# Convolution tiles in another order, and variances from transposes with summing squares

## The chip, the cores and the metric

The kernel runs on one core of one Trainium2 chip. The metric is the device time of one execution in microseconds; below 2407.17 us is the median of three runs of the kernel before (2405.49 to 2408.21).

## The reference, cut to what matters

An audio tower: four strided convolutions with a normalisation over the channels after each, a small network that pools the frames, then an attention layer and a layer of small feed-forward heads. The change touches the convolutions 1 to 3.

```python
def _conv(x, w, b, stride, pad):
    x = jnp.pad(x, ((0, 0), (0, 0), (pad, pad)), mode='reflect')
    ...  # convolution along the length, plus bias
def _cnorm(x, g, b):                       # x: (64, 128 channels, length)
    m = jnp.mean(x, axis=1, keepdims=True)
    v = jnp.var(x, axis=1, keepdims=True, ddof=1)
    return (x - m) * jax.lax.rsqrt(v + EPS) * g[None, :, None] + b[None, :, None]
h = relu(_cnorm(_conv(x, conv0_w, conv0_b, 5, 3), n0_w, n0_b))   # 10 taps, 2048 long
h = relu(_cnorm(_conv(h, conv1_w, conv1_b, 4, 2), n1_w, n1_b))   #  8 taps,  512 long
h = relu(_cnorm(_conv(h, conv2_w, conv2_b, 2, 1), n2_w, n2_b))   #  4 taps,  256 long
h = relu(_cnorm(_conv(h, conv3_w, conv3_b, 2, 1), n3_w, n3_b))   #  4 taps,  128 long
...  # pooling network, attention, feed-forward heads
```

## The kernel before

`conv_phase` (line 118) does the four convolutions, and other functions the rest after it. The 64 sequences go in 16 groups of 4. Channels lie on the 128 partitions, positions along the free dimension. Each operand of convolutions 1 to 3 is split into a high and a low half in the fp32r format, and three products of halves are summed, so a tile of 512 positions costs 3 x 8 = 24 matmuls of 512 columns in convolution 1 (a long tile) and 3 x 4 = 12 in convolutions 2 and 3 (a short tile). The means are taken out by weights that were centred beforehand.

A group has seven tiles, one in each slot: four of convolution 1 (`c1`, parts 0 to 3, one sequence each), two of `c2` (two sequences each) and one of `c3`. The list `TILES` (line 195) sets their order; `c2` part 1 and `c3` are those of the group before. The first layer runs in sets, one set (96 small matmuls in four banks, in 24 instructions a set as the profile counts them) at the head of each slot with a long tile, for the long tile that comes next. Each engine's programme is written out by hand, slot by slot, and runs in order; semaphores join them. The 14 groups in the middle run in a loop, two groups a round.

What is done to a tile number n after its last matmul, with the names and lines used below:

- ScalarE `square` (line 520): the square of the result with its bias, from PSUM.
- TensorE `var` (line 415): four matmuls of 128x128 squares by a column, which give each position's variance on the partitions.
- VectorE `centre` (line 629): result plus bias into `y`, which frees the bank.
- ScalarE `deviation` (line 526, `Sqrt`), VectorE `inverse` (line 624, reciprocal), TensorE `spread` (line 424): four transposes that lay the reciprocals along the free dimension in the bank `pr`.
- VectorE `normalise` (line 638), ScalarE `relu` (line 533) for the high half, VectorE `finish` (lines 650 and 653) for the low half; for `c3` line 647 writes the features instead.
- GpSimd `edges` (lines 324 to 327): four copies that add the reflected edges, without which the next layer's tile cannot start.

The first layer's set is taken out of PSUM by `take0`, a quarter at a time: ScalarE (line 514) the high half, VectorE (line 618) the low half, GpSimd `edges0` (lines 310 to 315) the edges. In a long slot ScalarE does `take0` of two quarters, `deviation`, `take0` of the other two, the relu of the tile before, then `square`. The statistics of the first layer's input, two groups ahead, are three small steps of TensorE at the ends of slots: `stat_z` (line 372), `stat_v` (line 381), `stat_t` (line 392); `split` (lines 335 and 338) on GpSimd follows at the group's end.

In a long slot `var` of the tile before stands before the first matmul and `spread` before the tenth; in a short slot before the sixth and after the last:

```python
total = len(PASSES) * taps[kind]
var_at, spread_at = (0, 9) if s else (5, 12)
tile(i, u, t, kind, part, var_at, spread_at)
```

Of the kernel before, what the change touches and what calls it, by code (L numbers as in the profile page):

```python
# [7 lines left out]
F32 = mybir.dt.float32  # L8
# [20 lines left out]
G = 4  # L29
# [88 lines left out]
def conv_phase(nc, sem, d, wts, feat, spare):  # L118
# [4 lines left out]
    with ExitStack() as ph:  # L123
# [25 lines left out]
        vcol = tmp("vcol", [P, 1])  # L149
# [14 lines left out]
        NT = BANK // P  # L164
        sd = tmp("sd", [P, NT])
# [4 lines left out]
        pv = ph.enter_context(nc.psum_tensor("pv", [P, NT], F32))  # L170
# [16 lines left out]
        s_tile, s_y, s_sq, s_var = sem("s_tile"), sem("s_y"), sem("s_sq"), sem("s_var")  # L187
# [7 lines left out]
        TILES = [("c1", 0), ("c2", 1), ("c1", 1), ("c3", 0), ("c1", 2), ("c2", 0), ("c1", 3)]  # L195
# [11 lines left out]
        def n_of(i, t):  # L207

            if isinstance(i, int) and i == 0:
                return {0: 1, 2: 2, 4: 3, 5: 4, 6: 5}[t]  # L210
            if isinstance(i, int) and i == NGRP:
                return SLOTS * NGRP - 1 + t
            return i * SLOTS + (t - 1)

        def n12_of(i, t):

            if isinstance(i, int) and i == 0:
                return n_of(i, t)
            if isinstance(i, int) and i == NGRP:
                return (SLOTS - 1) * NGRP  # L220
            return i * (SLOTS - 1) + (t - (1 if t >= 3 else 0))
# [6 lines left out]
        def prev(i, t):  # L228

            at = [x[0] for x in slots(i)].index(t)  # L230
            if at > 0:
                return (i,) + slots(i)[at - 1]
            if isinstance(i, int) and i == 0:
                return None
            return (i - 1, SLOTS - 1) + TILES[-1]

# [66 lines left out]
        @block.gpsimd  # L303
        def _(pool):
            def edges0(m, buf):

                pool.wait_ge(s_a0free, (m + 1) * NQ)
                mark(pool, s_poolmark)
                h, e = h0[buf], R0 - PAD1
                pool.tensor_copy(h[:, :, 0:PAD1, 1:M], h[:, :, e - PAD1:e, 0:M - 1]).then_inc(s_halo0, 1)  # L310
                pool.tensor_copy(h[:, :, e:R0, 0:M - 1], h[:, :, PAD1:2 * PAD1, 1:M]).then_inc(s_halo0, 1)
                for to, at in ((0, 4), (1, 3)):
                    pool.tensor_copy(h[:, :, to, 0:1], h[:, :, at, 0:1]).then_inc(s_halo0, 1)
                for to, at in ((e, e - 2), (e + 1, e - 3)):
                    pool.tensor_copy(h[:, :, to, M - 1:M], h[:, :, at, M - 1:M]).then_inc(s_halo0, 1)

            def edges(i, t, kind, part):
                pool.wait_ge(s_lo, n12_of(i, t))
                mark(pool, s_poolmark)
                if kind == "c1":  # L320
                    v, e = h1[:, :, part, :, :].unsqueeze(2), R1_ - 1
                else:
                    v, e = h2[:, :, 2 * part:2 * part + 2, :, :], R2 - 1
                pool.tensor_copy(v[:, :, :, 0, 1:M], v[:, :, :, e - 1, 0:M - 1]).then_inc(s_halo, 1)  # L324
                pool.tensor_copy(v[:, :, :, e, 0:M - 1], v[:, :, :, 1, 1:M]).then_inc(s_halo, 1)
                pool.tensor_copy(v[:, :, :, 0, 0:1], v[:, :, :, 2, 0:1]).then_inc(s_halo, 1)
# [12 lines left out]

            def body(i, u):  # L340
                for t, kind, part in slots(i):
                    if set_at(i, t):
                        edges0(set_at(i, t)[0], set_at(i, t)[1])
                    before = prev(i, t)
                    if before and before[2] != "c3":
                        edges(*before)
                if ahead(i):
                    split(i + 2, u)
            for g in range(2):
                split(g, g)  # L350
            edges0(0, 0)
            iterations(pool, body)
            edges(*prev(NGRP, 0))
            edges(*prev(NGRP, 1))

        @block.tensor
        def _(pe):
# [51 lines left out]
            def var(n, b):  # L409

                pe.wait_ge(s_sq, n)
                if not isinstance(n, int) or n > 1:
                    pe.wait_ge(s_sd, n - 1)
                for x in range(NT):
                    m = pe.matmul(pv[:, x:x + 1], sq[b][:, x * P:(x + 1) * P], vcol[:, :], start=True, stop=True)  # L415
                m.then_inc(s_var, 1)
# [10 lines left out]
            def tile(i, u, t, kind, part, var_at=None, spread_at=None):  # L427
# [7 lines left out]
                elif kind == "c2":  # L435

                    pe.wait_ge(s_halo, (n12_of(i, 2) if part == 0 else n12_of(i - 1, 6)) * 4)
# [5 lines left out]
                for at in range(total):  # L443
                    if at == var_at and prev(i, t):
                        var(n - 1, 1 - b)
                    if at == spread_at and prev(i, t):
# [4 lines left out]
                if spread_at == total:  # L451
                    spread(n - 1)

            def body(i, u):
                for t, kind, part in slots(i):
                    s = set_at(i, t)
                    if s:
                        m, _, nxt = s
                        if nxt:
                            pe.wait_ge(s_split, i + 2)  # L460
                        if ahead(i) and part == 1:
                            pe.wait_ge(s_zused, i + 3)
                        if ahead(i) and part == 2:
                            pe.wait_ge(s_sdx, i + 3)
                        if ahead(i) and part == 3:
                            pe.wait_ge(s_xn, i + 3)
                        conv0(m, 1 - u if nxt else u, 0 if nxt else part + 1)
                    total = len(PASSES) * taps[kind]
                    var_at, spread_at = (0, 9) if s else (5, 12)
                    tile(i, u, t, kind, part, var_at, spread_at)  # L470
                    if ahead(i) and (kind, part) == ("c1", 0):
                        stat_z(i + 2, u, (i * G + 2) * NQ)
                    if ahead(i) and (kind, part) == ("c1", 1):
                        stat_v(i + 2, (i * G + 3) * NQ)
                    if ahead(i) and (kind, part) == ("c1", 2):
                        stat_t(i + 2, (i * G + 4) * NQ)
# [15 lines left out]
            var(n - 1, n % 2)  # L492
            spread(n - 1)
            tile(NGRP, 0, 0, "c2", 1)
            var(n, (n - 1) % 2)
            spread(n)
            tile(NGRP, 0, 1, "c3", 0)
            var(n + 1, n % 2)
# [3 lines left out]
        def _(act):  # L502
# [13 lines left out]
            def square(n, b, kind):  # L516
                act.wait_ge(s_tile, n)
                if not isinstance(n, int) or n > 2:
                    act.wait_ge(s_var, n - 2)
                act.activation(sq[b][:, :], pc[:, b, :], ACT.Square, bias=bc[:, BIAS[kind]:BIAS[kind] + 1]).then_inc(s_sq, 1)  # L520

            def deviation(n):
                act.wait_ge(s_var, n)
                if not isinstance(n, int) or n > 1:
                    act.wait_ge(s_rc, n - 1)
                act.activation(sd[:, :], pv[:, :], ACT.Sqrt, bias=epsc[:, 0:1]).then_inc(s_sd, 1)
# [9 lines left out]
            def body(i, u):  # L536
                for t, kind, part in slots(i):
                    n, b = n_of(i, t), bank_of(i, u, t)
                    before = prev(i, t)
                    if ahead(i) and first_after(i, t, 3):  # L540
# [19 lines left out]
            for t, kind, part in slots(NGRP):  # L560
                n, b = n_of(NGRP, t), bank_of(NGRP, 0, t)
                deviation(n - 1)
                relu(*prev(NGRP, t), n - 1, 1 - b)
                square(n, b, kind)
            deviation(n)

        @block.vector
        def _(dve):
# [8 lines left out]
            dve.memset(vcol[:, :], 1.0 / (C - 1))  # L577
# [48 lines left out]
            def centre(n, b, kind):  # L626

                dve.wait_ge(s_sq, n)
                dve.tensor_scalar(y[b][:, :], pc[:, b, :], bc[:, BIAS[kind]:BIAS[kind] + 1], None, ALU.add).then_inc(s_y, 1)  # L629

# [25 lines left out]
            def windows(i, u, t):  # L656
# [3 lines left out]
                if ahead(i) and first_after(i, t, 3):  # L660
                    inverse_x(i + 2)
                if ahead(i) and t == 5:
                    normalise_x(i + 2, u)

            def body(i, u):
                for t, kind, part in slots(i):
                    n, b = n_of(i, t), bank_of(i, u, t)
                    before = prev(i, t)
# [3 lines left out]
                    if before:  # L672
                        inverse(n - 1)
                    if set_at(i, t):
                        take0(set_at(i, t)[0], set_at(i, t)[1], range(2, NQ))
                    if kind != "c1":
                        centre(n, b, kind)
                    if before:
                        normalise(*before, n - 1, 1 - b)
                        finish(*before, n - 1, 1 - b)  # L680
                    if kind == "c1":
                        centre(n, b, kind)
# [25 lines left out]
            for t, kind, part in slots(NGRP):  # L708
                n, b = n_of(NGRP, t), bank_of(NGRP, 0, t)
                inverse(n - 1)  # L710
                normalise(*prev(NGRP, t), n - 1, 1 - b)
                finish(*prev(NGRP, t), n - 1, 1 - b)
                centre(n, b, kind)
# [1356 lines left out]
```

## Time and profile before

| | |
|---|---|
| median of three runs | 2407.17 us |
| profiled execution | 2407.08 us |
| its span | 2405.3 us |
| TensorE busy | 2152.8 us, 90% |
| VectorE, ScalarE, GpSimd busy | 1311.9, 925.6, 579.3 us |
| convolution matmuls (line 449) | 2112, 556.4 us busy |
| `var` matmuls (line 415) | 896, 112.8 us busy |

The convolution stage takes about the first 870 us of the span. A busy time sums the rows of an engine; rows of TensorE overlap, so what an instruction costs in its stream is read from start to start.

### The profile page before, as it was taken

Reading aid. Unit: us, or ns where it says so; the run is one execution under the profiler, and the core shown is the slowest. Engines: PE = TensorE matmul, PEld = TensorE weight load, DVE = VectorE, ACT = ScalarE, POOL = GpSimd, SP = SyncE. Lnnn points to the kernel's source line nnn. Section 1 sums busy time; section 2 is a strip of 40 time slices with the busy share of each in tenths; the row PEclk is TensorE's granted clock in tenths of the full one; section 3 lists DMA queues with packets and bytes.
Section 4 is the critical chain, followed back from the end, with each engine's and each line's share of the span. In section 5 each row is a group of like instructions: output and inputs, shape, how many; then the busy total and the mean of one; then the engine's idle time right before and its main releaser. Section 6 shows DMA issues by size and latency. Waiting matters only on the chain. (4 is left out here: it accounts for less than half of the span.)

```text
span 2405.3 us, 44958 instructions
## 1 busy us (share of the span) xinstructions
PE 2152.8 (90%) x17043; PEld 1434.4 (60%) x17043; DVE 1311.9 (55%) x2176; ACT 925.6 (38%) x1567; POOL 579.3 (24%) x1260
## 2 busy tenths in 40 slices
PE   4999999999999969998849999994999999999677
PEld 2777777777777748886625555551444444444346
DVE  4666666666666545553443333333456665666575
ACT  1333333334333323332224444442344555454222
POOL 1333433334333200002802333330011101111101
PEclk7999999999999979998659999995999999999555
DMA  2000000000000000000000000000000000000001
GB/s 73 19 10 10 9 17 9 9 9 9 17 0 0 1 25 1 0 0 1 1 0 2 1 0 0 0 2 0 1 1 1 1 0 0 0 0 1 1 0 35
DMA packets 17032, 15.96 MB, mean 7 GB/s; under 512 B 11697, under 2 KB 13681, under 8 KB 16945
## 3 DMA queue, kind: packets, MB, share of 16 engines
q1 hardware_dynamic: 16944, 14.77, 2.1%
q8 instruction: 59, 0.97, 0.2%
q14 instruction: 29, 0.23, 0.0%
HBM read 12.66 MB, written 2.10 MB: 6 GB/s over the span
## 5 line engine op out<-in xcount | busy, mean ns | idle before, releaser
L449 PE MATMUL pc<-cv_h,cv_ws 128*128 128x512 f32 x2112 | 556.4, 409 | 14.9 <-POOL cv_h L327 14.6
L449 PEld LDWEIGHTS pc<-cv_h,cv_ws 128*128 128x128 f32 x2112 | 385.3, 190 | 111.8 <-issue 24.0
L1653 DVE TENSOR_REDUCE mx_mx<-mx_pS 128x8 f32<-128x1024 f32 x128 | 150.8, 1221 | 158.6 <-PE mx_pS L1468 158.6
L629 DVE TENSOR_SCALAR tok<-pc,cv_bc 128x512 f32<-128x512 f32 x112 | 84.1, 751 | 221.4 <-ACT tok L520 221.4
L786 PE MATMUL ml_p<-ml_z1s,ml_w2s 128*128 128x512 f32 x768 | 179.7, 393 | 0.0
L520 ACT ACTIVATE tok<-pc,cv_bc 128x512 f32<-128x512 f32 x112 | 77.0, 687 | 235.4 <-PE pc L449 235.4
L618 DVE SCALAR_TENSOR_TENSOR cv_h<-pa,cv_h 128x512 fp32r<-128x512 f32 x256 | 162.3, 675 | 5.0 <-ACT cv_h L514 4.1
L786 PEld LDWEIGHTS ml_p<-ml_z1s,ml_w2s 128*128 128x128 f32 x768 | 144.3, 189 | 29.4
L1552 ACT ACTIVATE mx_exT<-mx_pS 128x1024 f32<-128x1024 f32 x128 | 124.1, 1021 | 96.1 <-PE mx_pS L1483 96.1
L324 POOL CAST cv_h<-cv_h 128x254 fp32r<-128x254 f32 (+1 forms) x96 | 44.7, 465 | 433.5 <-DVE cv_h L653 433.4
L514 ACT ACTIVATE cv_h<-pa 128x512 fp32r<-128x512 f32 x256 | 138.0, 597 | 23.9 <-PE pa L404 23.9
L1396 POOL TENSOR_TENSOR mx_prod<-mx_raw,mx_wg 128x1024 f32<-128x1024 f32 x16 | 31.0, 1936 | 472.3 <-DVE mx_wg L1616 472.3
L533 ACT ACTIVATE cv_h<-tok,cv_cols 128x512 fp32r<-128x512 f32 x96 | 69.6, 725 | 166.3 <-DVE tok L638 166.3
L415 PEld LDWEIGHTS pv<-cv_vcol,tok 128*128 128x128 f32 x896 | 112.1, 191 | 16.6 <-ACT tok L520 3.7
L415 PE MATMUL pv<-cv_vcol,tok 128*128 128x1 f32 x896 | 112.8, 247 | 2.5 <-ACT tok L520 2.3
L1156 POOL TENSOR_TENSOR at_yw<-at_yw 128x256 f32<-128x256 f32 x64 | 46.4, 725 | 230.9 <-DVE at_yw L1307 230.9
L1302 DVE RECIPROCAL at_rs<-at_pX 128x8 f32<-128x8 f32 x64 | 13.3, 207 | 162.2 <-PE at_pX L1240 156.7
L1298 DVE TENSOR_REDUCE at_mx<-at_pS 128x8 f32<-128x1024 f32 x64 | 78.3, 1223 | 41.8 <-PE at_pS L1194 41.8
L807 ACT ACTIVATE ml_z<-ml_p,weights 128x512 f32<-128x512 f32 x64 | 44.1, 690 | 146.8 <-PE ml_p L786 146.8
L1444 PE MATMUL mx_pM<-mx_sxT,weights 128*128 128x512 f32 x160 | 92.7, 662 | 4.0 <-ACT mx_qT L1531 2.3
L424 PE MATMUL pr<-cv_ident,cv_rc 128*128 128x128 f32 x448 | 70.0, 279 | 25.1 <-DVE cv_rc L624 25.1
L638 DVE SCALAR_TENSOR_TENSOR tok<-tok,cv_cols,pr 128x512 f32<-128x512 f32 x112 | 82.8, 739 | 12.3 <-PE pr L424 12.3
(275 smaller groups left out, 3957.2 us busy)
## 6 DMA issues: line engine op xcount, KB each, us to landing
cv_xw<-x SPq DMA_DIRECT2D x16, 512.0 KB, 3.3
out<-tok SPq DMA_DIRECT2D x16, 128.0 KB, 2.0
weights<-mlp_w SPq DMA_DIRECT2D x1, 1024.0 KB, 7.4
feat<-w SPq DMA_DIRECT2D x1, 512.0 KB, 5.9
feat<-w SPq DMA_DIRECT2D x2, 256.0 KB, 6.6
weights<-ffq SPq DMA_DIRECT2D x1, 320.0 KB, 3.4
weights<-mlp_w SPq DMA_DIRECT2D x1, 256.0 KB, 4.9
weights<-selg SPq DMA_DIRECT2D x1, 168.0 KB, 3.3
```

Source lines behind the costliest of these rows:

```text
L415: m = pe.matmul(pv[:, x:x + 1], sq[b][:, x * P:(x + 1) * P], vcol[:, :], start=True, stop=True)
L449: m = pe.matmul(pc[:, b, :], ws[:, a, first_tap[kind] + k, :], src[k][:, c], start=(at == 0), stop=(at == total - 1))
L514: act.activation(phases0(buf, HI, q), windows0(q), ACT.Relu).then_inc(s_hi0, 1)
L520: act.activation(sq[b][:, :], pc[:, b, :], ACT.Square, bias=bc[:, BIAS[kind]:BIAS[kind] + 1]).then_inc(s_sq, 1)
L618: dve.scalar_tensor_tensor(phases0(buf, LO, q), windows0(q), 0.0, phases0(buf, HI, q).bitcast(F32), ALU.max, ALU.subtract).then_inc(s_a0fr ...
L629: dve.tensor_scalar(y[b][:, :], pc[:, b, :], bc[:, BIAS[kind]:BIAS[kind] + 1], None, ALU.add).then_inc(s_y, 1)
L638: dve.scalar_tensor_tensor(yn[b][:, :], y[b][:, :], cols[:, g:g + 1], pr[:, :], ALU.mult, ALU.mult).then_inc(s_yn, 1)
L786: m2 = pe.matmul(p2[:, m, :], w2s[:, a, k, m * P:(m + 1) * P], z1s[1 - r % 2][:, b, k, :], start=(i == 0 and k == 0), stop=(i == 2 and k = ...
L1298: dve.tensor_reduce(mx[:, :].rearrange("p (i c) -> p i c", c=R1)[:, :, 0:HG], pS[:, :, 0:HG * P].rearrange("p i (h u) -> p i h u", h=HG), ...
L1444: m = pe.matmul(pM[:, :], wqk[:, NE if k == KK else k - KQ, :], sxT[:, :], start=True, stop=True)
L1552: act.activation(exT[:, ns, :], pS[:, ns, :], ACT.Exp, scale=SCALE).then_inc(s_exp, 1)
L1653: dve.tensor_reduce(mx[:, :, :].rearrange("p e (n c) -> p n e c", c=HP)[:, ns, :, DH], pS[:, ns, :].rearrange("p n (e t) -> p n e t", e=NE ...
```

## The change

The slots are put in another order: `c1` parts 1 and 2 stand next to each other, and `c2` part 0 ends the group. Each variance is now made thus: ScalarE's `centre` (Identity with the bias) writes `y`; TensorE's `turn` transposes `y` in four pieces into a bank `pt`; ScalarE's `deviation` squares each piece with a summed output into a column of `vs`, waits for these and takes the `Sqrt` with the factor 1/127. The squares by ScalarE, the four matmuls by a column and VectorE's `centre` are gone. A tile that precedes a short tile is no longer finished in that short slot: `due` lists what a slot finishes, which is nothing in a short slot after a long one, two tiles in the slot after that (the long one's `spread` behind the set, the short one's in the tile), and one otherwise.

```diff
-        TILES = [("c1", 0), ("c2", 1), ("c1", 1), ("c3", 0), ("c1", 2), ("c2", 0), ("c1", 3)]
+        TILES = [("c1", 0), ("c2", 1), ("c1", 1), ("c1", 2), ("c3", 0), ("c1", 3), ("c2", 0)]
...
+        def due(i, t):
+            before = prev(i, t)
+            if not before:
+                return []
+            if TILES[t][0] != "c1" and before[2] == "c1":
+                return []
+            two = prev(*before[:2])
+            return [two, before] if before[2] != "c1" and two[2] == "c1" else [before]
... GpSimd, in each slot after edges0
-                    before = prev(i, t)
-                    if before and before[2] != "c3":
-                        edges(*before)
+                    for old in due(i, t):
+                        if old[2] != "c3":
+                            edges(*old)
... TensorE
-            def var(n, b):
-                pe.wait_ge(s_sq, n)
+            def turn(n, b):
+                pe.wait_ge(s_y, n)
                 if not isinstance(n, int) or n > 1:
-                    pe.wait_ge(s_sd, n - 1)
+                    pe.wait_ge(s_sq, (n - 1) * NT)
+                mark(pe, s_pemark)
                 for x in range(NT):
-                    m = pe.matmul(pv[:, x:x + 1], sq[b][:, x * P:(x + 1) * P], vcol[:, :], start=True, stop=True)
-                m.then_inc(s_var, 1)
+                    m = pe.transpose(pt[:, x * P:(x + 1) * P], y[b][:, x * P:(x + 1) * P], ident[:, :])
+                m.then_inc(s_yT, 1)
...
                         conv0(m, 1 - u if nxt else u, 0 if nxt else part + 1)
-                    var_at, spread_at = (0, 9) if s else (5, 12)
-                    tile(i, u, t, kind, part, var_at, spread_at)
+                    old = due(i, t)
+                    if len(old) == 2:
+                        spread(n_of(*old[0][:2]))
+                    tile(i, u, t, kind, part, 0 if s else 4, 11 if old else None)
                     if ahead(i) and (kind, part) == ("c1", 0):
                         stat_z(i + 2, u, (i * G + 2) * NQ)
...                      # stat_v now after c1 part 2, stat_t after c1 part 3
... ScalarE
-            def square(n, b, kind):
+            def centre(n, b, kind):
                 act.wait_ge(s_tile, n)
...
-                act.activation(sq[b][:, :], pc[:, b, :], ACT.Square, bias=bc[:, BIAS[kind]:BIAS[kind] + 1]).then_inc(s_sq, 1)
+                act.activation(y[b][:, :], pc[:, b, :], ACT.Identity, bias=bc[:, BIAS[kind]:BIAS[kind] + 1]).then_inc(s_y, 1)
-            def deviation(n):
-                act.wait_ge(s_var, n)
+            def deviation(n, b):
+                act.wait_ge(s_yT, n)
+                for x in range(NT):
+                    cols = slice(x * P, (x + 1) * P)
+                    act.activation(sq[b][:, cols], pt[:, cols], ACT.Square, accum_out=vs[b][:, x:x + 1]).then_inc(s_sq, 1)
+                act.wait_ge(s_sq, n * NT)
...
-                act.activation(sd[:, :], pv[:, :], ACT.Sqrt, bias=epsc[:, 0:1]).then_inc(s_sd, 1)
+                act.activation(sd[:, :], vs[b][:, :], ACT.Sqrt, bias=epsc[:, 0:1], scale=1.0 / (C - 1)).then_inc(s_sd, 1)
... ScalarE, in each slot
                     if set_at(i, t):
                         take0(set_at(i, t)[0], set_at(i, t)[1], range(0, 2))
-                    if before:
-                        deviation(n - 1)
+                    if prev(i, t):
+                        deviation(n - 1, 1 - b)
+                    if len(old) == 2:
+                        relu(*old[0], n - 2, b)
                     if set_at(i, t):
                         take0(set_at(i, t)[0], set_at(i, t)[1], range(2, NQ))
-                    if before and kind == "c1":
-                        relu(*before, n - 1, 1 - b)
-                    square(n, b, kind)
-                    if before and kind != "c1":
-                        relu(*before, n - 1, 1 - b)
+                    if old:
+                        relu(*old[-1], n - 1, 1 - b)
+                    centre(n, b, kind)
... VectorE, in each slot
+                    if len(old) == 2:
+                        normalise(*old[0], n - 2, b)
                     windows(i, u, t)
                     if set_at(i, t):
                         take0(set_at(i, t)[0], set_at(i, t)[1], range(0, 2))
-                    if before:
+                    if prev(i, t):
                         inverse(n - 1)
+                    if len(old) == 2:
+                        finish(*old[0], n - 2, b)
                     if set_at(i, t):
                         take0(set_at(i, t)[0], set_at(i, t)[1], range(2, NQ))
-                    ...  # centre, normalise and finish of the tile before
+                    if old:
+                        normalise(*old[-1], n - 1, 1 - b)
+                        finish(*old[-1], n - 1, 1 - b)
```

## Rows read from the trace of the kernel before

**Rows 1.** Busy time by stretch: PE, PEld, DVE, ACT, POOL, granted clock, DMA, GB/s.

```profile
507.00:557.00 50.00, 48.06 (x332) 37.31 (x331) 32.78 (x53) 18.95 (x37) 18.49 (x50) 1.00 0.03 10
...
1184.00:1188.00 4.00, 4.00 (x21) 4.00 (x20) 2.31 (x4) 1.04 (x3) 3.69 (x4) 0.50 0.00 0
```

**Rows 2.** Waits of TensorE from 100 to 810 us: total, times, longest.

```profile
PE pr L424 <- DVE cv_rc L624: 21.9, 42, 0.5
PE pc L449 <- POOL cv_h L327: 5.9, 14, 1.0
```

**Rows 3.** Timeline of TensorE in one group: start, length, line, instructions, wait.

```profile
507.59 0.95 PE L415 MATMUL pv<-cv_vcol,tok 128*128 128x1 f32 x8
508.39 1.87 PE L449 MATMUL pc<-cv_h,cv_ws 128*128 128x512 f32 x7
...
510.63 0.98 PE L404 MATMUL pa<-cv_xs,cv_w0s 32*128 32x256 f32 x24
511.55 1.05 PE L415 MATMUL pv<-cv_vcol,tok 128*128 128x1 f32 x8
512.46 2.34 PE L449 MATMUL pc<-cv_h,cv_ws 128*128 128x512 f32 x9
515.32 0.65 PE L424 MATMUL pr<-cv_ident,cv_rc 128*128 128x128 f32 x4 [0.52 <-DVE cv_rc L624]
515.73 3.75 PE L449 MATMUL pc<-cv_h,cv_ws 128*128 128x512 f32 x15
519.40 0.64 PE L381 MATMUL pa<-cv_prod,cv_selv 128*32 128x256 f32 x8
...
555.18 1.88 PE L372 MATMUL pa<-cv_xw,cv_gram 128*128 128x512 f32 x4
556.50 1.72 PE L449 MATMUL pc<-cv_h,cv_ws 128*128 128x512 f32 x5
```

**Rows 4.** Groups of ScalarE's instructions by line: count, busy us, mean ns, idle before.

```profile
L514 ACT ACTIVATE cv_h<-pa 128x512 fp32r<-128x512 f32 x256 | 138.0, 597 | 23.9 <-PE pa L404 23.9
...
L520 ACT ACTIVATE tok<-pc,cv_bc 128x512 f32<-128x512 f32 x112 | 77.0, 687 | 235.4 <-PE pc L449 235.4
...
L1270 ACT ACTIVATE at_sT<-at_pX 128x128 f32<-128x128 f32 x64 | 17.7, 277 | 1.1 <-PE at_pX L1217 0.9
...
L1783 ACT ACTIVATE fg_lg<-fg_lg 128x16 f32<-128x16 f32 x16 | 3.5, 216 | 24.7 <-DVE fg_lg L1832 24.7
```

**Rows 5.** Timeline of TensorE: transposes of real data in a later stage.

```profile
1162.31 1.07 PE L931 MATMUL po_pt<-weights,po_fin 128*128 128x128 f32 x8
...
1185.56 1.95 PE L931 MATMUL po_pt<-weights,po_fin 128*128 128x128 f32 x8
```

**Rows 6.** Timeline of ScalarE, VectorE and GpSimd in the same group.

```profile
512.46 0.73 ACT L533 ACTIVATE cv_h<-tok,cv_cols 128x512 fp32r<-128x512 f32 x1 [1.47 <-DVE tok L638]
513.29 0.69 DVE L653 TENSOR_TENSOR cv_h<-tok,cv_h 128x512 fp32r<-128x512 f32 x1 [0.24 <-ACT cv_h L533]
...
514.15 0.40 POOL L324 CAST cv_h<-cv_h 128x254 fp32r<-128x254 f32 x1 [9.28 <-DVE cv_h L653]
...
514.95 0.19 POOL L327 CAST cv_h<-cv_h 128x2 fp32r<-128x2 f32 x1
515.10 0.17 DVE L624 RECIPROCAL cv_rc<-cv_sd 128x4 f32<-128x4 f32 x1
515.18 1.25 DVE L618 SCALAR_TENSOR_TENSOR cv_h<-pa,cv_h 128x512 fp32r<-128x512 f32 x2
...
516.61 0.61 POOL L310 CAST cv_h<-cv_h 128x508 fp32r<-128x508 f32 x1 [1.47 <-DVE cv_h L618]
...
518.16 0.78 POOL L315 CAST cv_h<-cv_h 128x2 fp32r<-128x2 f32 x2
...
548.24 1.09 ACT L514 ACTIVATE cv_h<-pa 128x512 fp32r<-128x512 f32 x2 [0.21 <-PE pa L404]
549.32 0.26 ACT L526 ACTIVATE cv_sd<-pv,cv_epsc 128x4 f32<-128x4 f32 x1
```

More of the change, by code:

```diff
@@ L148, in conv_phase @@
         selv = tmp("selv", [P, BAND])
-        vcol = tmp("vcol", [P, 1])
         onesm = tmp("onesm", [P, P])
@@ L164, in conv_phase @@
         NT = BANK // P
+        vs = [tmp(f"vs{i}", [P, NT]) for i in range(2)]
         sd = tmp("sd", [P, NT])
@@ L169, in conv_phase @@
         pc = ph.enter_context(nc.psum_tensor("pc", [P, 2, BANK], F32))
-        pv = ph.enter_context(nc.psum_tensor("pv", [P, NT], F32))
+        pt = ph.enter_context(nc.psum_tensor("pt", [P, BANK], F32))
         pr = ph.enter_context(nc.psum_tensor("pr", [P, BANK], F32))
@@ L186, in conv_phase @@
         s_split, s_xhi = sem("s_split"), sem("s_xhi")
-        s_tile, s_y, s_sq, s_var = sem("s_tile"), sem("s_y"), sem("s_sq"), sem("s_var")
+        s_tile, s_y, s_yT, s_sq = sem("s_tile"), sem("s_y"), sem("s_yT"), sem("s_sq")
         s_sd, s_rc, s_bc, s_yn = sem("s_sd"), sem("s_rc"), sem("s_bc"), sem("s_yn")
@@ L209, in n_of @@
             if isinstance(i, int) and i == 0:
-                return {0: 1, 2: 2, 4: 3, 5: 4, 6: 5}[t]
+                return {0: 1, 2: 2, 3: 3, 5: 4, 6: 5}[t]
             if isinstance(i, int) and i == NGRP:
@@ L220, in n12_of @@
                 return (SLOTS - 1) * NGRP
-            return i * (SLOTS - 1) + (t - (1 if t >= 3 else 0))
+            return i * (SLOTS - 1) + (t - (1 if t >= 4 else 0))
         def bank_of(i, u, t):
@@ L352, in _ @@
             iterations(pool, body)
-            edges(*prev(NGRP, 0))
-            edges(*prev(NGRP, 1))
+            for t, _, _ in slots(NGRP):
+                for old in due(NGRP, t):
+                    edges(*old)
         @block.tensor
@@ L425, in spread, with tile @@
                 m.then_inc(s_bc, 1)
-            def tile(i, u, t, kind, part, var_at=None, spread_at=None):
+            def tile(i, u, t, kind, part, turn_at=None, spread_at=None):
                 n, b = n_of(i, t), bank_of(i, u, t)
@@ L435, in tile @@
                 elif kind == "c2":
-                    pe.wait_ge(s_halo, (n12_of(i, 2) if part == 0 else n12_of(i - 1, 6)) * 4)
+                    pe.wait_ge(s_halo, (n12_of(i, 2) if part == 0 else n12_of(i - 1, 5)) * 4)
                     src = [h1[:, :, 2 * part:2 * part + 2, k:k + S2 * (S3 - 1) + 1:S2, :] for k in range(K2)]
@@ L443, in tile @@
                 for at in range(total):
-                    if at == var_at and prev(i, t):
-                        var(n - 1, 1 - b)
-                    if at == spread_at and prev(i, t):
+                    if at == turn_at and prev(i, t):
+                        turn(n - 1, 1 - b)
+                    if at == spread_at:
                         spread(n - 1)
@@ L450, in tile @@
                 m.then_inc(s_tile, 1)
-                if spread_at == total:
-                    spread(n - 1)
             def body(i, u):
@@ L460, in body @@
                             pe.wait_ge(s_split, i + 2)
+                        if part == 0:
+                            pe.wait_ge(s_xn, min(i + 2, NGRP) if isinstance(i, int) else i + 2)
                         if ahead(i) and part == 1:
                             pe.wait_ge(s_zused, i + 3)
-                        if ahead(i) and part == 2:
+                        if ahead(i) and part == 3:
                             pe.wait_ge(s_sdx, i + 3)
-                        if ahead(i) and part == 3:
-                            pe.wait_ge(s_xn, i + 3)
                         conv0(m, 1 - u if nxt else u, 0 if nxt else part + 1)
-                    total = len(PASSES) * taps[kind]
-                    var_at, spread_at = (0, 9) if s else (5, 12)
-                    tile(i, u, t, kind, part, var_at, spread_at)
+                    old = due(i, t)
+                    if len(old) == 2:
+                        spread(n_of(*old[0][:2]))
+                    tile(i, u, t, kind, part, 0 if s else 4, 11 if old else None)
                     if ahead(i) and (kind, part) == ("c1", 0):
                         stat_z(i + 2, u, (i * G + 2) * NQ)
-                    if ahead(i) and (kind, part) == ("c1", 1):
-                        stat_v(i + 2, (i * G + 3) * NQ)
                     if ahead(i) and (kind, part) == ("c1", 2):
-                        stat_t(i + 2, (i * G + 4) * NQ)
+                        stat_v(i + 2, (i * G + 4) * NQ)
+                    if ahead(i) and (kind, part) == ("c1", 3):
+                        stat_t(i + 2, (i * G + 5) * NQ)
             pe.wait_ge(s_prep, 5)
@@ L491, in _ @@
             n = n_of(NGRP, 0)
-            var(n - 1, n % 2)
+            spread(n - 2)
+            turn(n - 1, n % 2)
             spread(n - 1)
             tile(NGRP, 0, 0, "c2", 1)
-            var(n, (n - 1) % 2)
+            turn(n, (n - 1) % 2)
             spread(n)
             tile(NGRP, 0, 1, "c3", 0)
-            var(n + 1, n % 2)
+            turn(n + 1, n % 2)
             spread(n + 1)
@@ L514, in take0 @@
                     act.activation(phases0(buf, HI, q), windows0(q), ACT.Relu).then_inc(s_hi0, 1)
-            def square(n, b, kind):
+            def centre(n, b, kind):
                 act.wait_ge(s_tile, n)
                 if not isinstance(n, int) or n > 2:
-                    act.wait_ge(s_var, n - 2)
-                act.activation(sq[b][:, :], pc[:, b, :], ACT.Square, bias=bc[:, BIAS[kind]:BIAS[kind] + 1]).then_inc(s_sq, 1)
-            def deviation(n):
-                act.wait_ge(s_var, n)
+                    act.wait_ge(s_yn, n - 2)
+                act.activation(y[b][:, :], pc[:, b, :], ACT.Identity, bias=bc[:, BIAS[kind]:BIAS[kind] + 1]).then_inc(s_y, 1)
[5 more added lines that the diff above has]
+                act.wait_ge(s_sq, n * NT)
                 if not isinstance(n, int) or n > 1:
                     act.wait_ge(s_rc, n - 1)
-                act.activation(sd[:, :], pv[:, :], ACT.Sqrt, bias=epsc[:, 0:1]).then_inc(s_sd, 1)
+                act.activation(sd[:, :], vs[b][:, :], ACT.Sqrt, bias=epsc[:, 0:1], scale=1.0 / (C - 1)).then_inc(s_sd, 1)
             def relu(i, t, kind, part, n, b):
@@ L538, in body @@
                     n, b = n_of(i, t), bank_of(i, u, t)
-                    before = prev(i, t)
-                    if ahead(i) and first_after(i, t, 3):
+                    old = due(i, t)
+                    if ahead(i) and first_after(i, t, 4):
                         deviation_x(i + 2)
@@ L561, in _ @@
                 n, b = n_of(NGRP, t), bank_of(NGRP, 0, t)
[L562 to L565, printed above, removed]
+                old = due(NGRP, t)
+                deviation(n - 1, 1 - b)
+                if len(old) == 2:
+                    relu(*old[0], n - 2, b)
+                relu(*old[-1], n - 1, 1 - b)
+                centre(n, b, kind)
+            deviation(n, b)
         @block.vector
@@ L575, in prep @@
                 dve.wait_ge(sem, done[sem.name])
-            dve.memset(vcol[:, :], 1.0 / (C - 1))
             dve.memset(onesm[:, :], 1.0 / C)
@@ L624, in inverse @@
                 dve.reciprocal(rc[:, :], sd[:, :]).then_inc(s_rc, 1)
-            def centre(n, b, kind):
-                dve.wait_ge(s_sq, n)
-                dve.tensor_scalar(y[b][:, :], pc[:, b, :], bc[:, BIAS[kind]:BIAS[kind] + 1], None, ALU.add).then_inc(s_y, 1)
             def normalise(i, t, kind, part, n, b):
@@ L659, in windows @@
                     products(i + 2, u)
-                if ahead(i) and first_after(i, t, 3):
+                if ahead(i) and first_after(i, t, 4):
                     inverse_x(i + 2)
-                if ahead(i) and t == 5:
+                if ahead(i) and t == 6:
                     normalise_x(i + 2, u)
@@ L667, in body @@
                     n, b = n_of(i, t), bank_of(i, u, t)
-                    before = prev(i, t)
+                    old = due(i, t)
+                    if len(old) == 2:
+                        normalise(*old[0], n - 2, b)
                     windows(i, u, t)
@@ L671, in body @@
                         take0(set_at(i, t)[0], set_at(i, t)[1], range(0, 2))
-                    if before:
+                    if prev(i, t):
                         inverse(n - 1)
+                    if len(old) == 2:
+                        finish(*old[0], n - 2, b)
                     if set_at(i, t):
                         take0(set_at(i, t)[0], set_at(i, t)[1], range(2, NQ))
[L676 to L682, printed above, removed]
+                    if old:
+                        normalise(*old[-1], n - 1, 1 - b)
+                        finish(*old[-1], n - 1, 1 - b)
             products(0, 0)
@@ L709, in _ @@
                 n, b = n_of(NGRP, t), bank_of(NGRP, 0, t)
+                old = due(NGRP, t)
+                if len(old) == 2:
+                    normalise(*old[0], n - 2, b)
                 inverse(n - 1)
-                normalise(*prev(NGRP, t), n - 1, 1 - b)
-                finish(*prev(NGRP, t), n - 1, 1 - b)
-                centre(n, b, kind)
+                if len(old) == 2:
+                    finish(*old[0], n - 2, b)
+                normalise(*old[-1], n - 1, 1 - b)
+                finish(*old[-1], n - 1, 1 - b)
             inverse(n)
```

## The prediction

> **What bounds the kernel now.** I read the busy time by stretches first, then what TensorE waits for, then one group of the convolution stage as a timeline, then the durations by line. In a steady group TensorE is busy 48.06 of 50 us and ScalarE 18.95, at a granted clock of 1.00, the 2.4 GHz level [rows 1]. So the stage (53 to about 870 us of the span) is bound by TensorE's instruction stream, and only two things can move it: how long that stream is, and where it stands still. It stands still in two places [rows 2]: 42 waits of `spread` for the reciprocal of the deviations (21.9 us) and 14 waits of a short tile for the copied edges (5.9 us). These are 14 groups, so 27.8/14 = 1.99 us a group. The rest of the kernel is not touched.
>
> **The change part by part.**
>
> *Variance matmuls out, transposes in.* `var` is 4 f32 matmuls that run as 8 instructions. From its first instruction to the next convolution matmul the stream spends 508.39 - 507.59 = 0.80 us in a short tile, where the five matmuls before it keep the loads going, and 512.46 - 511.55 = 0.91 us behind a set's matmuls [rows 3]. With three of the seven tiles at 0.80 and four at 0.91 the mean is 0.86. `turn` is 4 transposes of 128x128, each one instruction. Two rows bound it: the 4 transposes of `spread` take 515.73 - 515.32 = 0.41 us in the stream [rows 3], and 8 transposes of real data at line 931 take 1.07 us with the last one's tail [rows 5], so 0.53 for four. In the stream the tail lies under the next matmul, so I take 0.44, near the first. The saving is 0.86 - 0.44 = 0.42 us a tile, and 112 tiles give 47 us (bounds 37 and 50).
>
> *Old waits.* All 1.99 us a group go if their causes go: `spread` now stands 11 matmuls behind `turn` in place of 9, and the reciprocal no longer waits behind a relu on ScalarE; the short tile c3 now has two tiles between it and the edges that it reads. Over 15 groups 30 us.
>
> *What is put in their place.* ScalarE gets `centre` for `square` (same 0.69 us for 512 columns with a bias column [rows 4]) and, new, four `Square` with a summed output on 128 columns before each `Sqrt`. VectorE loses its `centre`; it was not the bound (32.78 of 50 us [rows 1]), so this alone is worth nothing. Call the time of the four squares S. No row has a summed output. The nearest: one ACTIVATE of 128x128 out of PSUM takes 0.277 us, the shortest ACTIVATE 0.216 (128x16) [rows 4]; two L514 run in 1.09 [rows 6] against 0.597 each [rows 4], so neighbours overlap by 0.10. Lower bound: the sum comes free, S = 4 x 0.277 - 3 x 0.10 = 0.8. Upper bound: the sum is read out by an instruction of its own as long as the shortest one, with no overlap, S = 4 x (0.277 + 0.216) = 2.0. I take the readout with the next square overlapping it, 0.39 each, S = 1.6.
>
> Now the chain in a long tile that follows a short one (three of seven slots), counted from the first matmul of the set at the head of the slot. The set's results are there 1.0 us later (line 404 at 510.63, its row 0.98 long [rows 3]); two L514 to 2.1 [rows 6]. On TensorE the set takes 0.92, the older tile's `spread` 0.41, `turn` 0.44, so the transposes land near 1.95 and the squares start at 2.1. `Sqrt` is done at 2.1 + S + 0.1 + 0.26 = 2.45 + S, and 0.30 later (reciprocal 515.10, `spread` 515.32 [rows 3, 6], with the hand-over) `spread` can go: 2.75 + S. TensorE arrives there at 0.92 + 0.41 + 0.44 + 11 x 0.24 = 4.40 (15 matmuls in 519.40 - 515.73 = 3.67, so 0.24 each [rows 3]). Wait of `spread`: S - 1.65, nothing at 1.6.
>
> What is late next is the edges. Behind the `Sqrt` ScalarE has the older tile's relu (0.73, to 3.2 + S), VectorE the difference for the low half (0.69, to 3.9 + S) and then the last two of the set (1.25, to 5.15 + S), and only then do GpSimd's copies of the set's edges start: 516.61 to 518.94, 2.33 us, to 7.6 + S with the hand-over; and behind these on the same queue the long tile's own edges, 514.15 to 515.14, 1.0 us, to 8.65 + S [rows 6]. Two tiles wait for that. (a) In the first slot of a group the long tile is c1 part 3 of the group before, and c2 part 1 reads it: TensorE comes to it at 4.40 + 0.41 + 13 x 0.24 = 7.93, plus `stat_z` 556.50 - 555.18 = 1.32 [rows 3], so 9.25. Wait: S - 0.6 = 1.0 us. (b) c1 part 2 now follows c1 part 1 directly and needs the set's edges: TensorE comes at 7.93 + 0.92 = 8.85. Wait: 7.6 + S - 8.85 = S - 1.2 = 0.4 us. Before, a short tile of about 4 us lay between. New waits at S = 1.6: 1.4 us a group, over 15 groups 21 us. At S = 0.8 they are 0.2 (3 us in all). At S = 2.0 `spread` waits 0.35 in the three slots that follow a short tile, which leaves (a) at 1.05 and (b) at 0.45, and the tile of (b) waits another 0.3 for its own reciprocal: 2.85 us a group, 43 us.
>
> The moved `stat_v` and `stat_t` are the same instructions one or two slots later, and their inputs are ready then; the split on GpSimd (one per group) ends before the set's copies come due; the fetch of x on SP's queue waits for `stat_z`, which stays where it was. These cost nothing.
>
> *The end of the stage.* After the last long tile nothing lies beside the chain. Each of the two last tiles gains S and the 0.6 us of four transposes to their result (0.65 for the alone-standing `spread` [rows 3]) and loses the 1.05 us of `var`: +1.2 each at S = 1.6. The order before it (the long tile's chain now runs beside the last c2 tile) gives some of it back. I take +2 us (0 to 4).
>
> *Sum.* The profiled execution took 2407.08 us, 1.8 more than its span and 0.1 below the median of the runs. 2407.1 - 47 - 30 + 21 + 2 = 2353 us.
>
> **A rule that speaks against it.** Rows: through a group with 28 transposes in it (four a tile) the granted clock is 1.00 [rows 1], and with the change there are 56, some 6 of 46 us. The Trainium skill, "TensorE: Matmul & The Clock Gate", section "Part 4: PE-mode transpose", says that transpose mode does not count as work of the engine in the way a matmul does. By that rule longer strings of transposes could cost the fast clock, a rival below; the trace has no such loss at half the count.
>
> **The rivals.**
>
> (1) *Squares are cheap.* S = 0.8: 2407.1 - 47 - 30 + 3 + 1 = 2334 us. For it: the 128x128 ACTIVATE is short already [rows 4]. Against: the sum has to leave the engine by a write of its own for every 128 columns.
>
> (2) *ScalarE's chain becomes the bound (slower).* Above S = 1.9 every slot's centre and relu are late as well, and each further us of S is paid about 7 times a group. 77 - 2 = 75 us of gain over 15 groups is 5.0 a group, which is reached at 2.85 + 7 x (S - 2.0) = 5.0, so S = 2.3, or 0.58 us a square. At S = 2.6 the group loses 7.05 us: 2407.1 - 77 + 106 + 4 = 2440 us. For it: squares, `Sqrt`, relu and `centre` now stand one behind the other on one in-order queue, and the trace has no row for the summed output. Against: 0.58 is more than two of the shortest instructions on top of the square.
>
> (3) *The clock falls.* If one long tile a group ran at the 1.2 GHz level, its 24 matmuls would cost 0.82 of their time more (the 8 transposes of line 931 take 1.95 us where the granted clock is 0.50, against 1.07 [rows 1, 5]), 24 x 0.24 x 0.82 = 4.7 us, over 15 groups 71 us: 2353 + 71 = 2424. For it: the new waits lie next to strings of 8 transposes. Against: no stretch of the stage shows it now [rows 1], and a string is 0.85 us long.
>
> (4) *No net change.* The edges' copies are later than I count, by another 3.6 us a group, and eat the 54 us. GpSimd is busy only 18.49 of 50 us [rows 1], so its queue would have to stand in the wrong order; little speaks for it.
>
> **How the numbers follow.** Forecast (S from 1.1 to 2.1, 2340 to 2380 us): 0.70. Rival 1: 0.14. Rival 2: 0.09. Rival 3: 0.03. Rival 4: 0.04. The range goes from 2326 (rival 1 with `turn` at 0.41 and the end at nothing, 2330, less the few us that a measurement can be off) to 2388 (S = 2.0 gives 2407 - 47 - 30 + 43 + 3 = 2376; `turn` at its dearer bound 0.53 adds 10, the end 1); about 0.16 lies outside, nearly all above. Measured at 0.2% (4.8 us): faster 0.85, same 0.04, slower 0.11.
>
> **What would show it.** In the new profile: `turn` at four instructions and 0.4 to 0.5 us in TensorE's stream in place of 0.8 to 0.9; the waits of `spread` for the reciprocal gone or below 0.2 us each; a new wait of c2 part 1 for the edges of about 1 us once a group, and one of about 0.4 us before c1 part 2; each group shorter by 3 to 4.5 us; the four squares with what follows them to the `Sqrt` in 1.6 us. It is wrong if the squares take over 2.3 us, if the granted clock leaves 1.00 inside the stage, or if the edges hold a tile for longer than 2 us.

## The result, and the profile after

The kernel after takes 2340.14 us (median of 4 runs, 2339.29 to 2341.21), the one before 2407.24 (2405.49 to 2408.21): a ratio of 0.9722, interval 0.9705 to 0.9739, so 67 us less. The forecast was 2353, its range 2326 to 2388. The profiled execution took 2339.29 us, its span 2337.5.

Waits of TensorE from 100 to 770 us, after (as [rows 2]): total, times, longest.

```profile
PE pr L436 <- DVE cv_rc L644: 12.5, 5, 2.8
PE pc L461 <- POOL cv_h L337: 4.2, 4, 1.7
```

The 42 short waits of `spread` are gone, and five long ones have come that the prediction didn't have. Start of the first matmul of `stat_z`, once a group, after: start, length, line, instructions.

```profile
419.60 1.88 PE L383 MATMUL pa<-cv_xw,cv_gram 128*128 128x512 f32 x4
464.90 1.88 PE L383 MATMUL pa<-cv_xw,cv_gram 128*128 128x512 f32 x4
513.81 1.88 PE L383 MATMUL pa<-cv_xw,cv_gram 128*128 128x512 f32 x4
558.36 1.88 PE L383 MATMUL pa<-cv_xw,cv_gram 128*128 128x512 f32 x4
607.23 1.88 PE L383 MATMUL pa<-cv_xw,cv_gram 128*128 128x512 f32 x4
```

The groups take 45.30, 48.91, 44.55 and 48.87 us in turn: every second one, the one in which a round of the loop begins, is some 4 us longer. The loop takes 12 of the 16 groups, in six rounds, so it returns five times; the first two groups and the last two are written out (the 14 in the description of the kernel before should be 12). Before, the same two rows are at 504.72 and 555.18 ([rows 3] shows the second), 50.46 apart, and so is the next pair. One of the long groups, TensorE after (the bracket is the wait and who ended it):

```profile
503.19 0.60 PE L427 MATMUL pt<-cv_ident,tok 128*128 128x128 f32 x4
503.54 2.81 PE L461 MATMUL pc<-cv_h,cv_ws 128*128 128x512 f32 x11
508.74 0.65 PE L436 MATMUL pr<-cv_ident,cv_rc 128*128 128x128 f32 x4 [2.39 <-DVE cv_rc L644]
509.14 4.83 PE L461 MATMUL pc<-cv_h,cv_ws 128*128 128x512 f32 x13
...
523.26 0.60 PE L436 MATMUL pr<-cv_ident,cv_rc 128*128 128x128 f32 x4
523.62 3.28 PE L461 MATMUL pc<-cv_h,cv_ws 128*128 128x512 f32 x13
527.87 0.63 PE L427 MATMUL pt<-cv_ident,tok 128*128 128x128 f32 x4
528.25 2.81 PE L461 MATMUL pc<-cv_h,cv_ws 128*128 128x512 f32 x11
```

`turn` costs 503.54 - 503.19 = 0.35 us in the stream, and 0.38 behind a set. In this group `spread` stands 2.39 us, and the 13 matmuls behind it take 4.83 us where they otherwise take 3.28. ScalarE after, at the same place, and its squares in the next long slot:

```profile
504.48 0.60 ACT L526 ACTIVATE cv_h<-pa 128x512 fp32r<-128x512 f32 x1 [1.90 <-issue]
506.43 0.60 ACT L526 ACTIVATE cv_h<-pa 128x512 fp32r<-128x512 f32 x1 [1.35 <-issue]
...
520.89 0.28 ACT L540 ACTIVATE tok<-pt 128x128 f32<-128x128 f32 x1
521.06 0.20 ACT L540 ACTIVATION_READ_ACCUMULATOR tok<-pt 128x1 f32 x1
521.16 0.27 ACT L540 ACTIVATE tok<-pt 128x128 f32<-128x128 f32 x1
521.31 0.20 ACT L540 ACTIVATION_READ_ACCUMULATOR tok<-pt 128x1 f32 x1
521.41 0.28 ACT L540 ACTIVATE tok<-pt 128x128 f32<-128x128 f32 x1
521.56 0.21 ACT L540 ACTIVATION_READ_ACCUMULATOR tok<-pt 128x1 f32 x1
521.66 0.29 ACT L540 ACTIVATE tok<-pt 128x128 f32<-128x128 f32 x1
521.81 0.22 ACT L540 ACTIVATION_READ_ACCUMULATOR tok<-pt 128x1 f32 x1
522.07 0.30 ACT L544 ACTIVATE cv_sd<-cv_vs,cv_epsc 128x4 f32<-128x4 f32 x1
```

A square and its readout come every 0.25 us, and from the first square to the `Sqrt` it is 1.18 us. Ahead of the round's first two `take0` (line 526) ScalarE stands 1.90 and 1.35 us "on issue": it waits for nothing that the profile shows. There are five such pairs between 100 and 770 us, one at each return of the loop. Busy time by stretch, after (columns as [rows 1]):

```profile
100.00:150.00 50.00, 49.97 (x352) 38.35 (x351) 31.64 (x52) 31.85 (x113) 18.79 (x50) 1.00 0.05 17
...
506.00:508.70 2.70, 0.35 (x2) 0.00 (x0) 0.89 (x3) 2.15 (x11) 0.00 (x0) 1.00 0.01 3
508.70:514.00 5.30, 5.26 (x18) 4.26 (x19) 4.53 (x7) 2.08 (x4) 2.75 (x8) 0.68 0.00 0
```

Ahead of the first return, which is at some 223 us, TensorE is busy 49.97 of 50 us at a granted clock of 1.00. Behind the return shown the clock is 0.68 for 5.3 us, so for a part of these the 1.2 GHz level.

### The profile page after: what moved, and what is told of

It reads as the page before. It is cut to its first block and busy times, and to the rows that moved or that the text cites. A ratio compares the mean times of both kernels' runs of the same rounds, so it can differ in the third digit from the quotient of the medians.

```text
span 2337.5 us, 44968 instructions
## 1 busy us (share of the span) xinstructions
PE 2091.6 (89%) x16531; PEld 1378.9 (59%) x16595; DVE 1249.3 (53%) x2063; ACT 1058.9 (45%) x2463; POOL 586.3 (25%) x1260
## 5 line engine op out<-in xcount | busy, mean ns | idle before, releaser
L540 ACT ACTIVATE tok<-pt 128x128 f32<-128x128 f32 x448 | 118.0, 281 | 80.7 <-PE pt L427 80.7
L320 POOL CAST cv_h<-cv_h 128x508 fp32r<-128x508 f32 x64 | 39.0, 609 | 414.8 <-DVE cv_h L638 414.8
L1463 PE MATMUL mx_pM<-mx_sxT,weights 128*128 128x512 f32 x160 | 92.7, 662 | 4.0 <-ACT mx_qT L1550 2.3
L540 ACT ACTIVATION_READ_ACCUMULATOR tok<-pt 128x1 f32 x448 | 94.3, 211 | 0.0
L1287 ACT ACTIVATE at_cT<-at_pY 128x512 f32<-128x512 f32 x64 | 38.2, 597 | 111.9 <-PE at_pY L1230 111.9
```

The source lines that it names most:

```text
L540: act.activation(sq[b][:, cols], pt[:, cols], ACT.Square, accum_out=vs[b][:, x:x + 1]).then_inc(s_sq, 1)
L1463: m = pe.matmul(pM[:, :], wqk[:, NE if k == KK else k - KQ, :], sxT[:, :], start=True, stop=True)
```

## The experiments

My theory after the result: the order and the variances gain what they were meant to, the squares are cheaper than 1.6 us, and a new cost, ScalarE's loop jumping back, takes some 17 us (five returns between 100 and 770 us, at 3.3 us or a little more). Rivals: the long groups come from late edges, or from the squares' length on ScalarE's chain. Each ratio is to the kernel before, run in turn with it on the same chip.

**Order alone.** The new `TILES` and `due` with the old variance (squares of 512 columns by ScalarE, four matmuls by a column, centre on VectorE), `var` and `spread` at the new places.

```diff
             def deviation(n, b):
-                act.wait_ge(s_yT, n)
-                for x in range(NT):  ...   # four Square with accum_out
+                act.wait_ge(s_var, n)
```

> The new order of the tiles with the old variances (squares of 512 columns on ScalarE, four matmuls by a column, centre on VectorE). Theory (order and variances each give a part, and the gaps of ScalarE at the start of a loop round come from its longer loop body): TensorE's stream keeps var at 0.8 to 0.9 us a tile, the old waits of spread (21.9 us) and for the edges (5.9 us) are mostly gone, and ScalarE, whose loop body is about as short as before, shows no gap at the round's start: 2375 to 2390 us. Rival (the whole gain is in the variances): 2400 to 2410 us.

2364.78 us, ratio 0.984 (0.9821 to 0.9858): 38.5 us less, more than expected. TensorE's waits there, and one group's rows:

```profile
PE pc L460 <- POOL cv_h L337: 2.0, 2, 1.0
```

```profile
480.91 1.88 PE L383 MATMUL pa<-cv_xw,cv_gram 128*128 128x512 f32 x4
...
487.78 0.95 PE L426 MATMUL pv<-cv_vcol,tok 128*128 128x1 f32 x8
488.59 2.81 PE L460 MATMUL pc<-cv_h,cv_ws 128*128 128x512 f32 x11
...
528.58 1.88 PE L383 MATMUL pa<-cv_xw,cv_gram 128*128 128x512 f32 x4
```

No wait of `spread` is left, and for edges two of 1.0 us, in the last two groups; the group takes 47.67 us. `var` now costs 0.81 us (488.59 - 487.78) also in a slot with a set, since it stands behind `spread` and not behind the set: a saving of the order that I had not counted.

**Variances alone.** The new variance in the old order.

```diff
-                    var_at, spread_at = (0, 9) if s else (5, 12)
+                    var_at, spread_at = (0, 11) if s else (4, 12)
```

> The old order of the tiles with the new variances (centre on ScalarE, transposes, squares with sums), spread before the twelfth matmul of a long tile. Theory: the stream gains 0.5 us a tile (56 us), but ScalarE still has the older tile's relu ahead of the squares, so spread waits about 0.5 to 0.8 us three times a group and the short tile waits for its edges, and the 5 gaps of ScalarE at a round's start (about 2.5 us of TensorE's time each) are there: 2365 to 2380 us. Rival (the order gives nothing): 2335 to 2345 us. Rival on the gaps (they belong to the order): no gaps here.

2384.93 us, 0.9923 (0.9905 to 0.9942), 5 us more than the top of what was expected. Waits in its trace:

```profile
PE pc L450 <- POOL cv_h L327: 19.6, 15, 1.9
ACT cv_h L515 <- issue: 17.2, 10, 2.1
...
PE pr L425 <- DVE cv_rc L628: 14.6, 5, 3.0
```

The five pairs of gaps are here too, without the new order. And TensorE waits 19.6 us, 15 times, for the edges that now come behind the squares: in the old order a short tile needs them at once.

**ScalarE's loop written out.** The kernel after, ScalarE's programme alone without the loop.

```diff
-            iterations(act, body)
+            for i in range(NGRP):
+                body(i, i % 2)
```

> The changed kernel, with ScalarE's programme for the 16 groups written out and no loop on that engine; the other engines keep theirs. Theory (the gaps of 1.9 and 1.35 us before the first two instructions of a round are ScalarE's instructions being fetched again after the jump back, since its body no longer fits what is kept): no gaps, the 5 waits of spread for the reciprocal (12.5 us) go, 2326 to 2331 us. Rival (the gaps are a wait that the trace does not name, and stand wherever this slot stands): 2338 to 2342 us. Rival (instructions come slower in straight code of this length): gaps elsewhere, over 2345 us.

2320.79 us, 0.9651 (0.9633 to 0.9669): 0.0071 x 2406 = 17 us below the kernel after (11 to 23 by the two intervals), the fastest of all, and 5 us below the range that I expected. Its `stat_z` rows, TensorE's waits, and a stretch:

```profile
500.94 1.88 PE L383 MATMUL pa<-cv_xw,cv_gram 128*128 128x512 f32 x4
...
545.63 1.88 PE L383 MATMUL pa<-cv_xw,cv_gram 128*128 128x512 f32 x4
```

```profile
PE pc L461 <- POOL cv_h L337: 5.3, 3, 2.0
PE pr L436 <- DVE cv_rc L645: 1.8, 1, 1.8
```

```profile
500.00:550.00 50.00, 49.95 (x327) 37.68 (x326) 31.68 (x49) 29.49 (x103) 22.72 (x63) 1.00 0.06 16
```

No gap on issue, no fall of the clock, every group short (44.69 us); the four waits shown are of the last two groups and the tail. With the squares and the order unchanged, both rivals fall. From the first `stat_z` to the fourteenth it is 575.31 us, 594.89 in the kernel after: 19.6 us for five returns by the traces, 3.9 each.

**The kernel before with the same loop written out.** ScalarE there has 37 rows a group, against 93 after.

> The kernel before with ScalarE's programme written out, as a control. Theory (its short loop body showed no gaps, so there is nothing to gain): within 5 us of the kernel before, 2401 to 2410 us. Rival (writing the loop out speeds ScalarE up by itself, whatever the body): 2385 to 2395 us.

2407.76 us, 0.9996 (0.9987 to 1.0006). Writing out is worth nothing in itself, and with the short body the return costs nothing that shows.

**Four groups a round** in ScalarE's loop, so that there are two returns in place of five.

```diff
+            with act.Fori(0, 3) as quad:
+                for u in range(4):
+                    body(quad * 4 + (u + 2), u % 2)
```

> The changed kernel, with ScalarE's loop over four groups a round (3 rounds, 2 jumps back) in place of two (6 rounds, 5 jumps). Theory (each jump back to the start of a body that is not kept costs the same): 2 pairs of gaps of 1.9 and 1.4 us in place of 5, so about two fifths of what the loop costs, 17 to 19 us, is left: 2326 to 2331 us. Rival (the gaps grow with the body): 2335 us or more. Rival (the gaps recur with time, about every 93 us): 5 pairs, 2340 us.

2328.61 us, 0.9664 (0.9648 to 0.968), within what was expected. ScalarE's gaps:

```profile
315.82 0.60 ACT L526 ACTIVATE cv_h<-pa 128x512 fp32r<-128x512 f32 x1 [2.00 <-issue]
317.99 0.60 ACT L526 ACTIVATE cv_h<-pa 128x512 fp32r<-128x512 f32 x1 [1.56 <-issue]
```

A second pair stands at 499.14 (2.03 and 1.55), and there is none elsewhere: two returns, two pairs, and none shorter than with two groups a round. The two groups with a return take 49.17 and 49.24 us, the others 44.6 to 44.8.

**Squares twice**, on the written-out version: four more squares with sums, into columns that nothing reads, ahead of the real ones.

```diff
+                for x in range(NT):
+                    act.activation(again[:, cols], pt[:, cols], ACT.Square, accum_out=vagain[:, x:x + 1])
```

> As the one with ScalarE's programme written out, but each set of four squares with sums is run twice, the first time into a place nobody reads, so S goes from 1.1 to about 2.1 us. Theory (the prediction's chain: spread waits S - 1.6 in three slots, c2 part 1 waits about 1 us for its edges, c1 part 2 waits about 0.8 in all): 3 to 4.5 us a group, 45 to 65 us over the written-out one, 2373 to 2393 us. Rival (the squares are hidden behind the convolution whatever their length): within 10 us of the written-out one.

2381.54 us, 0.9903 (0.9885 to 0.9921): 60.7 us over the written-out version, 3.8 a group. TensorE's waits:

```profile
PE pr L437 <- DVE cv_rc L649: 13.0, 55, 0.2
PE pc L462 <- POOL cv_h L338: 7.8, 14, 2.2
PE pt L428 <- POOL cv_h L326: 7.7, 14, 0.6
```

From the first of the eight squares to the `Sqrt` it is 2.21 us, so S is near 2.1, and the prediction's three waits appear, at its places and as often: `spread` in all four long slots, up to 0.24 (0.35 forecast for S = 2.0), the tile that reads the long tile's edges and the one that reads the set's once a group each. So the steps of that chain were right. Its sizes were not: at S = 1.1 it has a wait of 0.5 us a group for the long tile's edges, and the written-out version has none until the last two groups. The waits shown are 28.5 us, about half of the loss, since a wait costs the stream more than its idle time: `spread` comes 3.05 us after the tile's first matmul in place of 2.66, 0.39 later, for an idle time of 0.24.

**Sums by VectorE**, on the kernel after: one square of 512 columns, and a reduction by VectorE, which makes ScalarE's body short again.

```diff
+                act.activation(sq[b][:, :], pt[:, :], ACT.Square).then_inc(s_sq, 1)
+                act.wait_ge(s_vs, n)
...
+                dve.tensor_reduce(vs[n_b][:, :], sq[n_b] in four pieces, AX.X, ALU.add).then_inc(s_vs, 1)
```

> The changed kernel with its loop on every engine, but one Square of 512 columns a tile in place of four with sums; VectorE adds up the four pieces (one reduction of 128x512 a tile), so ScalarE's loop body is about as short as in the kernel before. Theory (the gap at a round's start comes with the length of ScalarE's body): no gaps; S becomes 0.6 for the square, some 0.7 for the reduction and two hand-overs, 1.5 us in all, which costs up to about 1 us a group in waits for the edges: 2322 to 2340 us. Rival (any jump back costs it with this order of tiles): the 5 gaps stay, 2340 to 2355 us.

2357.13 us, 0.9782 (0.9765 to 0.9798): missed. The gaps on issue are gone, as the theory asks of a short body (45 rows a group), but the chain is longer, and TensorE's waits are 25.7 us between 100 and 770 us, against 16.7 in the kernel after. ScalarE and VectorE at one tile:

```profile
480.87 0.60 ACT L538 ACTIVATE tok<-pt 128x512 f32<-128x512 f32 x1
481.10 1.28 DVE L636 SCALAR_TENSOR_TENSOR cv_h<-pa,cv_h 128x512 fp32r<-128x512 f32 x2
482.30 0.68 DVE L642 TENSOR_REDUCE cv_vs<-tok 128x4 f32<-128x512 f32 x1
483.01 0.30 ACT L542 ACTIVATE cv_sd<-cv_vs,cv_epsc 128x4 f32<-128x4 f32 x1 [1.54 <-DVE cv_vs L642]
```

The reduction waits behind VectorE's `take0`, so that from the square to the `Sqrt` it is 2.14 us where the four squares take 1.18. I had weighed the instructions and not the queue in which one of them stands.

## Why the prediction came out as it did

Right in sign and within its range, at the lower edge of the forecast's own 2340 to 2380; 13 us too high, as four of its terms were off and partly cancel. That it came so near is in part luck: without the returns, which it lacks, the time would have been some 2321 to 2323 (the written-out version), below its range. Two of its signs failed as well: the waits of about 1 and 0.4 us a group did not come, and the clock, which was not to leave 1.00 inside the stage, did.

- *Variance matmuls out, transposes in, 47 us*: from order alone to the written-out version, in which only the variance differs beside the loop, it is 0.0189 x 2406 = 45.5 us, or 47.67 - 44.69 = 2.98 a group. The size holds by opposite errors: `turn` takes 0.35 us, below my lower bound of 0.41, and in the new order `var` cost 0.82 on average (six tiles of a group at 0.81, one at 0.91), not 0.86. Some 0.3 us a group are lost again at other places of the stream: from a set's first row to `turn` it is 1.04 us where it was 0.92 to `var`, for one.
- *Old waits, 30 us*: 38.5 with the order alone. I priced the idle time. In the stream a wait of 0.52 costs 0.66 [rows 3]: 515.32 - 512.46 less nine matmuls at 3.67/15 each; an estimate, 42 such differences of 0.14 are 6 us, and `var` at 0.10 less in three tiles of each of 16 groups is 5; the 2.0 us of new waits go off.
- *New waits, 21 us*: the mis-sized term. It hung on S = 1.6; the run shows 1.18 from the first square to the `Sqrt`, of which 0.1 was counted apart, so 1.1. That the sum is read out by an instruction of its own, 0.21 long, was right, but it overlaps its neighbours on both sides, not one. In the change only four waits for edges are left, 4.2 us. With this S its own formulas give 0.5 us a group at (a) and none at (b), some 2339 in all. That this meets the measured time is luck, as the 17 us of the returns are not in it; rival 1 (2334), for which the squares are cheap, came nearest of the times named.
- *The jump back*: not in the prediction at all. I counted ScalarE's instructions by their time only (18.95 of 50 us busy, so room enough) and took the loop as free, as it was before. The five returns cost 17 us.
- *End of the stage, +2 us*: from the `centre` of the last group's last tile to the next function's first matmul it is 774.95 to 811.49, 36.5 us; before, from that tile's square, 844.29 to 878.55, 34.3: +2.3.
- *The clock (rival 3)*: it did leave 1.00 inside the stage, but behind the stand of 2.4 to 2.8 us, in three of the five, not because of the transposes: with 56 of them a group it is 1.00 in every stretch without a return, in the written-out version throughout from 100 to 750 us. The loss was small: the three rounds with a fall take 93.4 to 93.9 us, the two without 92.7. The loss that the Trainium skill's "TensorE: Matmul & The Clock Gate", section "Part 4: PE-mode transpose", would have allowed did not come.

The account: 2407 - 38.5 (order) - 45.5 (variances) + 17 (returns) = 2340. It closes because each term is the difference of two runs in a row; taken the other way round the parts are not the same, as the variances alone gave 18.5 us, with the five returns and the waits for edges in them. So the two gains that were named are larger than forecast once the new waits are taken off (84 against 54), and a cost that wasn't named took 17 of them back.

## What to carry to other kernels

Price a change also by how many instructions it adds to each engine's loop body: an engine that is half idle can still stall its followers at every return of its loop, and gaps "on issue" at the head of each round show it. The length at which it begins is not one for all engines: TensorE's loop stayed in the written-out version, with 306 matmuls and 305 weight loads a group, and returned without a stand. If the gaps are there, write that engine's loop out or put more groups in a round. An added step in a chain costs nothing until the chain passes its slack, and then it is paid in each slot at once; so work out that point, and where the step queues.

## What the runs showed of the hardware

- A loop of two groups with 37 ScalarE rows each returns without a gap that shows. With 93 each it costs 1.9 to 2.1 us before the first instruction and 1.3 to 1.6 before the second, the same with four groups a round; with 45 each (sums by VectorE) nothing shows. Every long body here has the summed squares in it, so length and kind of instruction were not tested apart. The kernel's own instruction transfers rise too: page part 3, before and then after (packets, MB, share):

```profile
q14 instruction: 29, 0.23, 0.0%
```

```profile
q14 instruction: 56, 0.46, 0.1%
```

  Order alone has 28, sums by VectorE 28, variances alone 55, four groups a round 47; but the written-out version has 39 without a return, so that a longer programme alone adds some. That the longer body is fetched again at each return fits, but was only inferred; at which length it begins was not measured.
- A sum with the square costs an ACTIVATION_READ_ACCUMULATOR of 0.211 us (mean of 448) beside a square of 0.281, and the pair 0.25 us in a string.
- Four f32 transposes of 128x128 take 0.35 us in TensorE's stream, 0.38 behind a set.
- After a stand of 2.39 us the granted clock was 0.68 over the next 5.3 us, and 13 matmuls took 4.83 us in place of 3.28; after two of the five stands, of 2.43 and 2.49, it stayed at 1.00.
